# Windowed attention with routed experts: outputs of two key tiles in one batch, and two heads to a score bank where a block has 256 columns

### What does this kernel compute?

```python
xn = layernorm(x)
q, k, v = heads(xn @ Wq.T), heads(xn @ Wk.T), heads(xn @ Wv.T)
attn = where(abs(i - j) <= 128, q @ k.T * 8 ** -0.5, -inf)
s = (softmax(attn) @ v) @ Wo.T
e = argmax(xn @ centroids.T)                  # one expert of 8 for each token
alpha = sigmoid(aff[e])
h = relu(layernorm(xn, ln_g[e], ln_b[e]) @ w1[e].T + b1[e])
f = alpha * (xn + h @ w2[e].T + b2[e]) + (1 - alpha) * xn
out = x + s * silu(f)
```

### Which lines change?

Two adjacent output batches run together, behind every odd step (steps t - 3 and t - 2). The ring of probabilities holds four steps instead of three, each with the room that it needs. In steps with kt 0 and 3 two heads share one score bank, and one exponential of 512 columns reads both. Counts of semaphores follow (cut below).

```diff
-    RING = 3
+    RING = QT
...
-        probs = sb("probs", [P, RING, 4, 3 * P])
+        probs = sb("probs", [P, 4 * sum(P * (q_tiles(kt)[1] - q_tiles(kt)[0]) for kt in range(QT))])
...
+        def probs_of(t):
+            width = [P * (hi - lo) for lo, hi in map(q_tiles, range(QT))]
+            kt = t % QT
+            o = 4 * sum(width[:kt])
+            return probs[:, o:o + 4 * width[kt]].rearrange("p (j q) -> p j q", j=4)
...
-        ST_MORE = 4 * MAX_STEPS
+        def heads_together(t):
+            return 2 if t % QT in (0, QT - 1) else 1
+
+        def first_group(t):
+            return UNIT_GROUPS * (t // QT) + sum(4 // heads_together(kt) for kt in range(t % QT))
+
+        UNIT_GROUPS = sum(4 // heads_together(kt) for kt in range(QT))
+        ST_AGAIN, ST_MORE = first_group(FFN_AT), first_group(MAX_STEPS)
 
         def st_bank(n):
-            return ST + n % RINGS if n < ST_MORE else ST + n % (2 * RINGS)
+            return ST + (n + (2 if n >= ST_AGAIN else 0)) % (RINGS if n < ST_MORE else 2 * RINGS)
...
             def score(t, j):
...
-                n = 4 * t + j
+                heads = heads_together(t)
+                n = first_group(t) + j // heads
...
-                nc.tensor.matmul(ps[:, st_bank(n), 0:P * (hi - lo)], kst[0:97, b % 2, g, P * kt:P * (kt + 1)],
-                                 qst[0:97, u % QRING, P // QB * lo:P // QB * hi, j, :], start=True, stop=True).then_inc(st_full, 1)
+                if j % heads == 0:
...
+                    if n >= RINGS:
+                        ahead = RINGS if n <= ST_MORE else 2 * RINGS
+                        pe.wait_ge(exp_done, n - ahead + 1)
+                w = P * (hi - lo)
+                mm = nc.tensor.matmul(ps[:, st_bank(n), w * (j % heads):w * (j % heads) + w],
+                                      kst[0:97, b % 2, g, P * kt:P * (kt + 1)],
+                                      qst[0:97, u % QRING, P // QB * lo:P // QB * hi, j, :], start=True, stop=True)
+                if j % heads == heads - 1:
+                    mm.then_inc(st_full, 1)
...
-                                          lhs_v(b, kt, g, j), probs[:, t % RING, j, 0:P * (hi - lo)],
+                                          lhs_v(b, kt, g, j), probs_of(t)[:, j, :],
...
-                if LAG <= t < STEPS + LAG and not FFN_AT <= t < FFN_AT + LAG:
+                if t % 2 and t > LAG and t != FFN_AT + 1:
+                    weighted(t - LAG - 1)
                     weighted(t - LAG)
...
             def exponentials(t, j):
...
-                n = 4 * t + j
+                heads = heads_together(t)
+                n = first_group(t) + j
                 act.wait_ge(st_full, n + 1)
                 if j == 0 and t >= RING:
                     act.wait_ge(pv_done, t - RING + 1)
-                nc.scalar.activation(probs[:, t % RING, j, 0:P * (hi - lo)], ps[:, st_bank(n), 0:P * (hi - lo)],
-                                     ACT.Exp, scale=SCALE).then_inc(exp_done, 1)
+                src = ps[:, st_bank(n), 0:heads * P * (hi - lo)].rearrange("p (j q) -> p j q", j=heads)
+                nc.scalar.activation(probs_of(t)[:, heads * j:heads * j + heads, :], src, ACT.Exp, scale=SCALE).then_inc(exp_done, 1)
...
-                    if t < STEPS:
+                    if t < STEPS and j < 4 // heads_together(t):
                         exponentials(t, j)
```

More of the change, by code:

```diff
@@ L428, in place_q @@
                 else:
-                    sp.wait_ge(st_full, 16 * (2 * pair - QRING + 2))
+                    sp.wait_ge(st_full, UNIT_GROUPS * (2 * pair - QRING + 2))
                 if pair >= 2:
@@ L442, in place_k @@
                 if b >= 2:
-                    sp.wait_ge(st_full, 16 * G * (b - 1))
+                    sp.wait_ge(st_full, UNIT_GROUPS * G * (b - 1))
                 k_slots(sp, b, K_HI + K_LO)
@@ L548, in score @@
                 b, g = u // G, u % G
-                n = 4 * t + j
+                heads = heads_together(t)
+                n = first_group(t) + j // heads
                 lo, hi = q_tiles(kt)
[L551 to L563, removed]
-                nc.tensor.matmul(ps[:, st_bank(n), 0:P * (hi - lo)], kst[0:97, b % 2, g, P * kt:P * (kt + 1)],
-                                 qst[0:97, u % QRING, P // QB * lo:P // QB * hi, j, :], start=True, stop=True).then_inc(st_full, 1)
+                if j % heads == 0:
+                    if n == ST_MORE:
+                        pe.wait_ge(s_max, ITEMS * UNITS)
+                    if kt == 0 and j == 0:
+                        pe.wait_ge(m_placed[u % QRING], 16 * (u // QRING + 1))
+                        if u % G == 0 and b < 2:
+                            pe.wait_ge(kst_ones, b + 1)
+                    if n < 2:
+                        pe.wait_ge(kd_done, 3 + n)
+                    if n == 2:
+                        pe.wait_ge(lo_done, 1)
+                    if n >= RINGS:
[7 more added lines that the diff above has]
+                    mm.then_inc(st_full, 1)
             def weighted(t):
@@ L659, in feed_forward @@
             def feed_forward():
-                pe.wait_ge(exp_done, 4 * FFN_AT)
+                pe.wait_ge(exp_done, first_group(FFN_AT))
                 pe.wait_ge(s_max, first_item(FFN_AT))
@@ L749, in _ @@
                             maxima_item(first_item(t) + j)
-                if LAG <= t < STEPS + LAG and not FFN_AT <= t < FFN_AT + LAG:
+                if t % 2 and t > LAG and t != FFN_AT + 1:
+                    weighted(t - LAG - 1)
                     weighted(t - LAG)
-            pe.wait_ge(exp_done, 4 * STEPS)
+            pe.wait_ge(exp_done, first_group(STEPS))
             for h in range(2):
@@ L1192, in place_m @@
                 if u >= QRING:
-                    act.wait_ge(st_full, 16 * (u - QRING + 1))
+                    act.wait_ge(st_full, UNIT_GROUPS * (u - QRING + 1))
                 act.dma_start(raw(qst[96:97, u % QRING, :, :, :]), raw(mT[:, u % 2, :])).then_inc(m_placed[u % QRING], 16)
@@ L1337, in mask @@
                 lo, hi = q_tiles(kt)
-                pool.wait_ge(exp_done, 4 * t + 4)
+                pool.wait_ge(exp_done, first_group(t + 1))
                 w = P * (hi - lo)
@@ L1341, in mask @@
                 if kt > 0:
-                    v = probs[:, t % RING, :, 0:P]
+                    v = probs_of(t)[:, :, 0:P]
                     last = nc.gpsimd.affine_select(out=v, in_=v, compare_op=ALU.is_ge, fill=0.0, base=0,
@@ L1347, in mask @@
                 if kt < QT - 1:
-                    v = probs[:, t % RING, :, w - P:w]
+                    v = probs_of(t)[:, :, w - P:w]
                     nc.gpsimd.affine_select(out=v, in_=v, compare_op=ALU.is_ge, fill=0.0, base=0,
```

### What did one profiled run look like?

One profiled execution on the slowest core, in us unless ns is written; L12 is line 12 of the kernel. 1 busy time (PEld: TensorE's weight loads), 2 busy tenths in 40 slices (PEclk: granted clock), 3 DMA queues, 4 the chain that ended last, 5 costly groups with the idle time before them and its releaser, 6 DMA issues.

```text
span 236.3 us, 5380 instructions
## 1 busy us (share of the span) xinstructions
PE 218.7 (93%) x1743; PEld 156.9 (66%) x1743; DVE 166.4 (70%) x424; ACT 172.2 (73%) x438; POOL 139.0 (59%) x186
## 2 busy tenths in 40 slices
PE   7689998898999799999999999998999999999973
PEld 7335774565666466776899999985677666675522
DVE  7887876798868987476777766765865776763403
ACT  8656477698777558777877877777787787788851
POOL 6699059543498889345055545565545957884550
PEclk9999999999999999999999999999999999999998
DMA  6999500861323936670011100106932110104101
GB/s 199 309 210 222 144 19 3 124 69 45 98 65 76 131 91 224 181 144 16 0 36 36 36 33 33 44 33 188 165 76 56 28 46 4 44 6 134 46 0 47
DMA packets 31513, 20.44 MB, mean 86 GB/s; under 512 B 13072, under 2 KB 28560, under 8 KB 31488
## 3 DMA queue, kind: packets, MB, share of 16 engines
q1 hardware_dynamic: 29728, 17.43, 32.5%
q0 software_dynamic: 1248, 2.57, 3.6%
q10 hardware_dynamic: 512, 0.13, 0.3%
HBM read 9.74 MB, written 5.13 MB: 63 GB/s over the span
## 4 chain that ended last, share of the span: by engine, by line
PE 69%; DVE 8%; ACT 6%; POOL 4%; DMA 4%; issue 4%; SPq 3%; ACTq 0%; DVEq 0%; POOLq 0%
PE ps L564 15%; PE ps L580 14%; PE ps L541 11%; PE ps L650 9%; PE ps L638 9%; SPq L417 3%; ACT probs L1145 3%; DMA qst<-mT 3%; PE ps L499 2%; PE ps L716 1%; PE ps L503 1%; POOL rstd L1376 1%; PE ps L617 1%; PE ps L656 1%; PE ps L515 1%
## 5 line engine op out<-in xcount | busy, mean ns | idle before, releaser
L1145 ACT ACTIVATE probs<-ps 128x256 f32<-128x256 f32 (+1 forms) x256 | 98.4, 445 | 36.0 <-PE ps L564 33.9
L814 DVE TENSOR_REDUCE mneg<-ps 128x1 f32<-128x320 f32 (+1 forms) x192 | 91.3, 528 | 29.3 <-PE ps L541 28.4
L564 PE MATMUL ps<-qst,kst 97*128 97x256 f32 (+1 forms) x256 | 87.7, 361 | 1.5 <-DMA qst<-mT 0.7
L564 PEld LDWEIGHTS ps<-qst,kst 97*128 97x128 f32 x256 | 47.2, 189 | 36.6 <-ACT probs L1145 20.6
L541 PE MATMUL ps<-kst,qst 96*128 96x320 f32 (+2 forms) x256 | 63.5, 299 | 1.8 <-DVE qst L996 0.8
L1343 POOL TENSOR_SCALAR_AFFINE_SELECT probs<-probs 128x512 f32<-128x512 f32 x48 | 31.3, 652 | 37.0 <-ACT probs L1145 36.4
L541 PEld LDWEIGHTS ps<-kst,qst 96*128 96x128 f32 x256 | 44.7, 190 | 6.7 <-DVE mneg L814 2.3
L580 PE MATMUL ps<-probs,vp 128*32 128x256 f32 (+1 forms) x512 | 47.3, 444 | 0.7 <-POOL probs L1349 0.5
L1349 POOL TENSOR_SCALAR_AFFINE_SELECT probs<-probs 128x512 f32<-128x512 f32 x48 | 31.2, 650 | 18.1 <-ACT probs L1145 18.1
L1354 POOL DMA_INDIRECT f_dram<-ysb,dest x23 | 22.5, 977 | 25.4 <-DVE ysb L925 25.4
L638 PE MATMUL ps<-zT,pool_ws 128*128 (+1 forms) x184 | 24.5, 276 | 0.3 <-ACT khl L1200 0.3
(11 more groups left out here) (144 smaller groups left out, 244.9 us busy)
## 6 DMA issues: line engine op xcount, KB each, us to landing
wall<-in_w_ffn_dram SPq DMA_DIRECT2D x8, 514.0 KB, 7.7
qst<-qhl SPq DMA_DIRECT2D x84, 32.0 KB
kst<-khl SPq DMA_DIRECT2D x9, 256.0 KB, 5.7
xn<-in_x_dram SPq DMA_DIRECT2D x8, 256.0 KB, 2.8
z_dram<-pool_ws SPq DMA_DIRECT2D x1, 1483.5 KB, 17.1
pool_ws<-z_dram SPq DMA_DIRECT2D x1, 1483.5 KB, 7.6
zrow<-f_dram SPq DMA_DIRECT2D x4, 256.0 KB, 3.5
wall<-in_b_dram SPq DMA_DIRECT2D x1, 512.0 KB, 3.7
```

What stands on the lines that cost most here:

```text
L564: nc.tensor.matmul(ps[:, st_bank(n), 0:P * (hi - lo)], kst[0:97, b % 2, g, P * kt:P * (kt + 1)], qst[0:97, u % QRING, P // QB * lo:P // QB ...
L814: nc.vector.tensor_reduce(dst, src, AX.X, ALU.max, negate=True).then_inc(s_max, 1)
L1145: nc.scalar.activation(probs[:, t % RING, j, 0:P * (hi - lo)], ps[:, st_bank(n), 0:P * (hi - lo)], ACT.Exp, scale=SCALE).then_inc(exp_done, 1)
```

### How long did it take before?

| | |
|---|---|
| time, median of 3 | 239.31 us (238.84 to 240.16) |
| profiled execution | 238.06 us, span 236.3 us |
| busy: TensorE / VectorE / ScalarE / GpSimd | 218.7 / 166.4 / 172.2 / 139.0 us |
| 30 to 70 us: TensorE / VectorE / ScalarE | 36.44 / 32.15 / 31.37 us of 40 |
| 70 to 107 us: the same | 35.11 / 28.30 / 25.39 us of 37 |
| 165 to 200 us: the same | 34.65 / 24.65 / 27.40 us of 35 |
| 200 to 228 us: the same | 27.06 / 13.39 / 23.59 us of 28 |
| ScalarE waited for scores / GpSimd for exponentials | 33.9 / 36.4 us |
| chain, from 222.91 us | exponentials x7, 2.61 us |

### Faster or slower?

Slower: a run takes 1.5% more time than it did.

The kernel after takes 242.43 us (median of 4, 242.02 to 244.48) against 239.18 us before: ratio 1.015, 95% interval 1.0112 to 1.0187. It is 1.5% slower, where 232 us and a faster kernel were forecast. Ratios compare undisturbed executions alone and medians are of all executions, so where the two disagree the ratio counts.

The account below looks back on a forecast made before the run. TensorE was taken to bound the attention stages, by order as much as by columns: 239.3 - 8.8 (merges) - 1.5 (exponentials) + 3 (reserve) = 232 us, range 226.5 to 238.

Parts of the forecast that it names:

- The price of a merge: Attention stages: each merged pair of output batches saves 0.13 us in the batches and 0.21 us at one exit, 0.34 us.
- multiplying it by 26: Of 30 new pairs, some 26 lie where TensorE sets the pace: 26 x 0.34 = 8.8 us saved.
- The reserve of 3 us for VectorE and ScalarE: Estimated 3 us held back for VectorE and ScalarE running dry behind the longer batches.
- the 1.5 us for the longer exponentials: Last eight steps, ScalarE the limit: exponentials of 512 columns save 0.37 us in each of four steps, 1.5 us.
- The other side: Merged batch plus score outlasts two waiting maxima where VectorE is nearly full; 6 us added, 245 us; slower had chance 0.10.

### Why was the prediction wrong?

- **Main cause.** The order of the batches alone makes the kernel slower: with the batches merged and the ring of probabilities lengthened for it, it took 242.68 us, ratio 1.017 to the kernel before; with the shared banks and long exponentials alone, and the same longer ring, it took 238.69 us, ratio 1.000. With each row maximum taken over 64 keys in both kernels, the loss is gone (ratios 0.9947 and 0.9968), so TensorE loses the time to waits for VectorE. The output batches were TensorE's work for the time in which VectorE and ScalarE caught up. Merged, one of the two falls behind the wait. Around step 5 the moment at which the row maxima are ready stood 4.14 us behind the same projection with and without the merge; TensorE's idle time ahead of it grew from 0.70 to 1.68 us, and the work behind it from one batch to two, which put the next step 0.65 us later.
- **The price of a merge was right where it was read.** Two batches together were priced at 1.22 us and a score behind a batch at 0.38 us; the chain after the change shows 1.22 us, and 0.32 to 0.37 us for the score behind. The Trainium skill (TensorEngine Tiling (Array Packing), Key Properties) says that a change of tiling mode drains TensorE; the trace agrees in that the change costs time: a score behind a batch 32 columns wide took 0.38 us, and 0.17 us inside a run.
- **The step that failed: multiplying it by 26.** The prediction took TensorE to set the pace in 26 pairs, so that every batch there is paid for in full; it had read that from a clean stretch of the chain and from TensorE being busy for 34 to 36 us in each of several stretches of 35 to 40 us. The chain of waits of the kernel before, asked for steps 0 to 31 as a whole, would have said otherwise (shares of that stretch by line, as far as the answer gives them):

```profile
by line: PE ps L564 20.8%; PE ps L580 15.8%; PE ps L541 14.7%; SPq L417 9.4%; DMA qst<-mT 8.2%; POOL rstd L1376 3.6%; issue 3.6%; DMA qst<-qhl 2.9%; PE ps L499 2.5%; ACT zrow L1229 2.0%; POOL probs L1349 1.5%; PE ps L598 1.2%; PE ps L626 1.
```

  Scores, batches and maxima of TensorE are 51% of it; transfers, the queue that issues them and GpSimd are 26% (9.4 + 8.2 + 3.6 + 2.9 + 1.5). The batches (L580) are 15.8% of 81.0 us, 12.8 us; at 0.57 and 0.78 us the 29 batches of the stretch would be 19.5 us. So about a third of their time lay beside other waits and cost nothing on this chain (with the shared banks alone, in the old order, the chain held 13.0% of 81.5 us, 10.6 us). The same line with the batches merged alone:

```profile
by line: PE ps L570 20.0%; PE ps L586 17.5%; PE ps L547 11.7%; DVE mneg L821 8.4%; issue 6.4%; POOL rstd L1383 3.5%; ACT probs L1152 3.5%; PE ps L505 3.4%; PE ps L521 2.1%; ACT zrow L1236 2.1%; ACT vp L1109 1.8%; DVE gtmp L905 1.6%; PE ps L
```

  Now the batches (L586) are 17.5% of 83.5 us, 14.6 us, of 17.1 us that 14 merged pairs take at 1.22 us: together they are shorter, but a larger share of them is paid for. With row maxima and exponentials both cut to 64 columns in both kernels, the change is worth 2.5 us in all (ratios 0.9674 and 0.9778), not the 8.8 us forecast for the merges. In steps 32 to 55, eleven merges should have brought 3.7 us and brought 2.1 us with both cut (55.1 to 53.0 us), and nothing as the kernel stands (56.9 to 57.0 us). TensorE's time without work grew there from 1.4 to 2.4 us only; other waits lie inside its busy time. From a step's last score of 384 columns to the next step's first score it took 0.35 us (median of six) in the kernel after, the same with the maxima alone cut, and 0.18 us with the exponentials cut too: these are waits for ScalarE. The Trainium skill (Perfetto Trace Analysis, Identifying the Most-Contended Engine) warns that the matmul busy share is not a good measure of how near TensorE is to its limit; here it was 93% before, and merging did not shorten the time.
- **The reserve of 3 us for VectorE and ScalarE was half of what they took.** By the ratios, of 239 us: the change costs 3.6 us as it is, saves 0.5 us (within the measurement's uncertainty) with maxima of 224 instead of 483 ns in both kernels, and saves 2.5 us with short exponentials too. So VectorE took about 4 us and, once it is short, ScalarE about 2 us more (each to within 2 us, an estimate from the intervals of the ratios). Of the 10.9 us between the forecast (7.3 us saved) and the result, about 3 us are this reserve, and about 8 us of the 10.3 us forecast as savings did not come even with both cut; of these the 1.5 us for the longer exponentials could not show there, since the exponentials were cut. The cuts show whose time it was; at which of TensorE's places it is lost is shown only for step 5.
- **The other side was named, and its number is close by luck.** The prediction's strongest way to slower had VectorE running dry behind a longer batch, at 245 us, with a chance of 0.10 for slower. It went by the length of the gap and gave 0.63 us a pair; seen in step 5 the loss is 0.65 us, but by another mechanism: TensorE waits ahead of the batch, and VectorE's own times, counted from the projection, do not move.
- **The last eight steps gained less than forecast, and mostly for another reason.** From their start to the end of the kernel 23.2 us became 22.2 us, with 1.5 us forecast from the exponentials. The shared banks with long exponentials alone gave 0.3 us there, the merge alone 0.6 us. Why the merge gains there was not tested; no maxima are left in these steps, and six banks instead of three hold scores.
- **Left open.** About 1 us of the difference between the profiles lies ahead of step 0, where all engines have the same order; over the nine profiles step 0 begins between 29.2 and 30.8 us, and the kernel before has the earliest. How much a merge is worth in steps 0 to 31 with maxima and exponentials short was not measured cleanly, since TensorE's clock was lowered for 10.2 us in one of the two profiles. Moving the transposition of the maxima behind the merged batch gave a ratio of 1.0101 (1.0052 to 1.015) against 1.015 (1.0112 to 1.0187), too near to tell whether that one place matters by itself: its 3.9 us of waiting went, and waits for maxima products, exponentials and transposed maxima rose by 4.4 us together, in a profile whose clock was lowered for 6.8 us more.

### What carries over to other kernels?

Work of the bounding engine that depends on nothing recent is cover for its waits: before moving it together to save a switch of form, look at what the engine waits for just behind the place that it leaves. Price a saving by the pieces of the chain over the whole stage, not by one clean stretch times a count: here a busy share of over 90% was read as 8.8 us to be saved, while the chain held only 12.8 of the 19.5 us of batches. In this kernel, with rings of three banks and VectorE and ScalarE busy for 69 to 80% of the attention stretches, a batch of 1.2 us was long enough to cost time, and with both consumers cut short the same merge paid 2.5 us. Whether deeper rings would do as well was not tested.

### What did the runs show of the hardware that was not expected?

In the profile of the kernel after, TensorE's granted clock fell to the lower level behind one of the new waits. Windows of that trace (stretch, length, busy us and count of PE, PEld, DVE, ACT and POOL, granted clock, DMA share, GB/s):

```profile
44.80:47.00 2.20, 0.47 (x3) 0.29 (x3) 1.29 (x3) 1.94 (x6) 0.44 (x1) 1.00 1.03 122
47.00:47.38 0.38, 0.37 (x3) 0.20 (x3) 0.38 (x2) 0.00 (x0) 0.00 (x0) 1.00 1.15 156
47.40:50.80 3.40, 3.40 (x21) 1.71 (x21) 1.95 (x5) 1.62 (x5) 1.27 (x2) 0.50 0.90 95
50.80:55.00 4.20, 3.07 (x26) 2.65 (x28) 3.94 (x12) 3.39 (x13) 1.22 (x2) 1.00 0.43 58
```

Up to 47.00 us TensorE had been busy for 0.47 of 2.20 us; at 47.40 us the clock went from 2.4 to 1.2 GHz (0.50), and the merged batch that followed took 2.36 us instead of 1.28 us. The same place with the batches merged alone:

```profile
44.80:46.80 2.00, 0.32 (x4) 0.15 (x3) 1.31 (x3) 1.73 (x5) 0.25 (x1) 1.00 1.06 128
46.80:50.00 3.20, 3.20 (x29) 2.22 (x30) 2.99 (x7) 2.27 (x7) 1.27 (x2) 1.00 0.97 108
```

There TensorE had been busy for 0.32 of 2.00 us, and the clock stayed at 2.4 GHz (1.00). So the wait alone does not say whether the clock falls. The lowered clock is no part of the main cause: an execution of this kernel at a mean granted clock of 1.000 took 242.28 us, and the profiled one at 0.986 took 242.58 us.
